# Positions of two max-pass units on 64 rows each, in the last two chunks of an attention and MoE block

### Which function is being tuned?

```python
q = q + pe[None, None]
k = k + pe[None, None]
scores = jnp.einsum('bhtd,bhsd->bhts', q, k) / jnp.sqrt(jnp.asarray(D, q.dtype))   # H = 8, D = 64, T = 2048
scores = jnp.where(causal[None, None], scores, jnp.asarray(-jnp.inf, q.dtype))
probs = jax.nn.softmax(scores, axis=-1)
attn = jnp.einsum('bhts,bhsd->bhtd', probs, v)
...
x = _layernorm(x + attention(x)); x = _layernorm(x + ffn(x))
```

### What was edited?

For units of chunks 2 and 3 (28 of 40 units), the position matmul is taken out of the unit. Behind the key matmuls of two neighbouring units come two position matmuls, one for each unit: the first uses rows 0 to 63 of `q_hi_max` and `pos_hi`, the second rows 64 to 127, and they write to the two PSUM banks. `q_hi_max` holds the high part of q on both halves of the rows; the product of the low part of q with the positions is no longer in the maxima of these chunks. VectorE's code is unchanged: it is told of both units by the two position matmuls.

```diff
+PAIRED_FROM = 2
...
                 pe.matmul(into, a_hi[:, c, r, :], xt_hi[:, ks], start=True, stop=False)
-                pe.matmul(into, q_hi_lo[:, c, r, :], pos_hi[:, ks], start=False, stop=True).then_inc(S["max_scores_ready"], 1)
+                if c < PAIRED_FROM:
+                    pe.matmul(into, q_hi_lo[:, c, r, :], pos_hi[:, ks], start=False, stop=True).then_inc(S["max_scores_ready"], 1)
+
+            def pair_positions(u):
+
+                for side_of, v in enumerate((u, u + 1)):
+                    c, k, r = UNITS[v]
+                    width = UNIT_WIDTHS[v]
+                    rows_used = slice(side_of * D, (side_of + 1) * D)
+                    pe.matmul(max_ps[:, v % 2, 0:width], q_hi_max[rows_used, c, r, :], pos_hi[rows_used, k * CH:k * CH + width],
+                              start=False, stop=True).then_inc(S["max_scores_ready"], 1)
...
                 for u in units:
                     unit_scores(u)
+                    if UNITS[u][0] >= PAIRED_FROM and u % 2:
+                        pair_positions(u - 1)
```

### What does the profiler show before the change?

The page is one execution under the profiler, slowest core; times in us unless marked ns, Lnnn a source line. Parts: engine busy times, 40 slices in busy tenths (PEclk is TensorE's granted clock), DMA queues, the critical chain, the costliest instruction groups (busy, mean ns, idle before and its releaser), DMA issues.

```text
span 150.6 us, 2561 instructions; the slowest of 8 cores (149.4 to 150.6 us)
## 1 busy us (share of the span) xinstructions
PE 137.5 (91%) x836; PEld 116.6 (77%) x836; DVE 111.3 (74%) x283; ACT 71.7 (48%) x167; POOL 70.7 (47%) x69
## 2 busy tenths in 40 slices
PE   6988979899999999999999999999999999989710
PEld 2678758688888888888887899888888899789700
DVE  6297577988986848989868834879999523993983
ACT  3057932439352275453643516355653549538210
POOL 7307864927449833683744523476765550000000
PEclk9999999999999999999999999999999999999985
DMA  4989999910000000000000000000000000000001
GB/s 146 182 118 251 402 214 201 407 59 0 4 0 0 2 0 2 4 0 0 0 4 0 0 0 0 2 4 0 0 0 0 0 4 0 0 7 2 0 0 35
DMA packets 3433, 7.73 MB, mean 51 GB/s; under 512 B 790, under 2 KB 1308, under 8 KB 3420
## 3 DMA queue, kind: packets, MB, share of 16 engines
q1 hardware_dynamic: 3420, 7.57, 19.2%
HBM read 7.43 MB, written 0.13 MB: 50 GB/s over the span
## 4 chain that ended last, share of the span: by engine, by line
PE 75%; DVE 13%; DMA 5%; issue 4%; SPq 1%; DVEq 0%; ACT 0%
PE ps L877 6%; PE ps L867 5%; PE ps L869 5%; PE ps L870 5%; PE ps L868 5%; PE ps L893 5%; PE ps L890 5%; PE ps L845 5%; PE ps L891 5%; PE ps L962 5%; DMA wk<-in_wk 5%; PE ps L846 4%; PE ps L926 3%; PE ps L920 2%; PE ps L899 2%
## 5 line engine op out<-in xcount | busy, mean ns | idle before, releaser
L338 POOL TENSOR_TENSOR probs_lo<-probs,probs_hi 128x512 fp32r<-128x512 f32 (+3 forms) x40 | 46.9, 1172 | 44.9 <-ACT probs_hi L468 38.0
L464 ACT ACTIVATE probs<-ps 128x512 f32<-128x512 f32 (+3 forms) x40 | 21.4, 535 | 51.6 <-PE ps L877 51.4
L584 DVE TENSOR_TENSOR prob_sums<-prob_sums,probs 128x512 f32<-128x512 f32 (+3 forms) x36 | 33.1, 918 | 6.0 <-ACT probs L464 5.1
L468 ACT ACTIVATE probs_hi<-ps 128x512 fp32r<-128x512 f32 (+3 forms) x40 | 21.2, 529 | 0.0
L543 DVE TENSOR_REDUCE part_max<-ps 128x1 f32<-128x512 f32 x24 | 15.5, 684 | 7.0 <-PE ps L846 6.8
L890 PE MATMUL ps<-probs_hi,xr_hi 128*128 128x512 f32 (+3 forms) x40 | 16.1, 403 | 0.0
L845 PE MATMUL ps<-xt_hi,a_hi 128*128 128x512 f32 (+3 forms) x40 | 14.7, 371 | 1.5 <-DVE part_max L543 1.1
L877 PE MATMUL ps<-q_hi_max,pos_lo 68*128 68x512 f32 (+3 forms) x40 | 15.7, 393 | 0.0
L867 PE MATMUL ps<-a_hi,xt_hi 128*128 128x512 f32 (+3 forms) x40 | 15.7, 393 | 0.0
L869 PE MATMUL ps<-a_hi,xt_lo 128*128 128x512 f32 (+3 forms) x40 | 14.6, 366 | 0.0
L893 PE MATMUL ps<-probs_lo,xr_hi 128*128 128x512 f32 (+3 forms) x40 | 14.6, 365 | 0.0
(11 more groups left out here) (175 smaller groups left out, 276.1 us busy)
## 6 DMA issues: line engine op xcount, KB each, us to landing
keys<-in_keys SPq DMA_DIRECT2D x4, 512.0 KB, 11.0
w_ffn<-in_ew SPq DMA_DIRECT2D x2, 768.0 KB, 13.7
x_rows<-in_x_rows SPq DMA_DIRECT2D x4, 256.0 KB, 12.0
query_side<-in_query_side SPq DMA_DIRECT2D x1, 512.0 KB, 3.9
w_ffn<-in_aw SPq DMA_DIRECT2D x2, 256.0 KB, 10.9
wq_rest<-in_wq_rest SPq DMA_DIRECT2D x1, 256.0 KB, 4.1
wk<-in_wk SPq DMA_DIRECT2D x1, 256.0 KB, 6.9
gens<-in_gens SPq DMA_DIRECT2D x1, 256.0 KB, 10.9
```

Source lines behind the costliest of these rows:

```text
L338: pool.tensor_tensor(dst, src, high, ALU.subtract).then_inc(S[signal], 1)
L584: dve.tensor_tensor(sums, sums, new, ALU.add).then_inc(S["sums_added"], 1)
```

### How fast was the old version?

| | before |
|---|---|
| time, median of 3 runs | 152.79 us (152.72 to 152.96) |
| time of the profiled execution | 152.3 us |
| its span, slowest core | 150.6 us (cores 149.4 to 150.6) |
| granted TensorE clock, mean of a core | 0.981 to 0.990 |
| PE busy | 137.5 us, 91% |
| PEld (weight loads) busy | 116.6 us, 77% |
| DVE busy | 111.3 us, 74% |
| ACT busy | 71.7 us, 48% |
| POOL busy | 70.7 us, 47% |
| chain that ended last | PE 75%, DVE 13%, DMA 5%, issue 4% |

### Did it help?

New time over old: 1.0106, so slower.

| | before | after |
|---|---|---|
| time, median of 5 runs | 152.72 us (152.50 to 152.96) | 154.48 us (154.15 to 154.69) |
| ratio | 1 | 1.0106, 95% interval 1.0081 to 1.0131 |
| span of the profiled execution, median core of each die | 149.9 and 150.0 us | 151.9 and 152.1 us |
| PE busy, slowest core | 137.5 us | 139.6 us |
| PEld busy | 116.6 us | 113.4 us |

The kernel became 1.1% slower. PE is busy 2.1 us longer although it has the same number of matmuls to run and two of them may run at a time.

What follows compares the result with a forecast made beforehand. The prediction took TensorE to bound the touched stretch: 14 x 0.35 = 4.9 us for entering and leaving 64 rows, against 2.8 us hidden, about 2.1 us longer. It predicted 154.7 us, range 150.5 to 157.0.

Steps and rivals of the forecast that it cites:

- the sum: Over the 14 pairs: changes of row arrangement add 14 x 0.35 = 4.9 us against 2.8 us saved, about 2.1 us longer.
- TensorE sets the time there: In the stretch touched, PE is busy without a gap, so changes to its stream reach the end nearly in full.
- The overlap saves 2.8 us: In 14 pairs the shorter position matmul is hidden: 0.233 us in ten full pairs, less in diagonal ones, about 2.8 us.
- Leaving costs 0.2 us: Going from a pair's 64-row matmuls back to 128 rows costs about 0.2 us, as though weights are not loaded ahead.
- Entering costs 0.15 us: Going from 128-row matmuls into a pair's 64-row arrangement was estimated at 0.15 us, as a change like leaving.
- VectorE with little room: VectorE hears of a pair's first unit a matmul later; this hides, though 9.27 of 10 us busy leaves little room.
- its 0.06 and 0.175 us: In the two diagonal pairs of each chunk the overlap hides only about 0.06 and 0.175 us, by columns.

### Why the prediction came out near the measured time

**The cause.** The kernel became 1.06% slower (0.81 to 1.31%) because each pair is a visit: the position products of two units of the max pass run side by side on 64 rows each, and for them PE goes from matmuls on 128 rows to matmuls on 64 rows and back. A visit costs 0.37 us of PE's time, while a pair hides at most 0.23 us. The two stages that hold pairs run from one turn of the row maxima to the next, and the numbers are those of one core. The price is shown by a kernel that makes 28 visits with nothing paired: PE was busy 10.35 us longer in these stages than before, 0.37 us a visit. The gain is shown by a kernel that puts both halves of a pair on the same rows, so that they can't run side by side: PE was busy 2.91 us longer than in the changed kernel. So 14 visits cost 5.17 us, less 2.91 us, 2.26 us; in the changed kernel PE was busy 2.30 us longer. Of this 0.39 us went into time in which PE had stood idle; the stages became 1.91 us longer, and the medians differ by 1.76 us. Neither the new order of the matmuls nor the clock is the cause: the same order with all 128 rows took 1.0006 of the time before (0.9982 to 1.0029), and the granted clock was 1.00 in these stages in every kernel.

**How near the sum came.** The forecast put 14 visits at 0.35 us against 2.8 us hidden, 2.1 us longer. On the 152.79 us known then that is 154.9 us, and no step of it gives the 0.2 us less of the forecast of 154.7 us. Against the sum stand 2.30 us of PE's work and 1.76 us of time. That it came so near is in part luck: entering was put too high, leaving too low, and the idle time that took up 0.39 us was not in the sum.

**TensorE sets the time there: right, with a part that did not pass.** The forecast was that what happens to its stream reaches the end nearly in full. The stages with pairs grew by 1.91 us, the stage behind them did not change (45.21 and 45.17 us), and the medians moved by 1.76 us. But PE's work grew by 2.30 us, and 0.39 us of it did not pass. In the stage with the units of chunk 2 the kernel before let PE idle twice while it waited for VectorE: 0.35 us before it turned the maxima and 0.58 us before it made the output weights. After the change these are 0.12 and 0.42 us; a longer stream of matmuls takes up time that was lost anyway.

**The overlap saves 2.8 us: right.** That both halves run side by side was assumed. The trace shows two records of 0.49 us within 0.50 us, and with one half left out altogether the next matmul still came 0.42 us behind the start, against 0.43 us with both. Taking the overlap away, with both halves on the same rows, cost 2.91 us of PE's time and made the stages 2.64 us longer. The Trainium skill says the same on its page "TensorE: Matmul & The Clock Gate", in the part "Packing small matmuls — row/col tiling": it has small matmuls on different tiles of the array run concurrently, with starts about 4 ns apart for tiles of 32 rows. The trace agrees for these two of 64 rows, as far as its 0.01 us can tell.

**Leaving costs 0.2 us: somewhat too little.** This was read from the kernel before, where 64-row matmuls near its start are followed by matmuls on 128 rows that start late and a first group that lasts 1.16 instead of 1.06 us. Behind a full pair the next matmul came 0.43 instead of 0.23 us after the pair's start. The group behind it then needed another 0.05 to 0.10 us, and where it is one of eight matmuls it lasted the very 1.16 us; the forecast had counted both parts as 0.2 us, and they are 0.25 to 0.30 us.

**Entering costs 0.15 us: too much.** It was an estimate by likeness, since the kernel before had no such place without a wait in front of it. The pair started 0.32 us behind the key matmul instead of 0.23 us: 0.09 us. The two misses nearly cancel, by luck: a visit was put at 0.35 us and measures 0.37 us.

**What makes up a visit.** In the weight loads, a matmul on 128 rows has its weights loaded during the matmul ahead of it; a pair's load began only as the pair started, after the load path had stood still for 0.36 us, and so did the load of the first matmul behind the pair (0.24 us). That fits an array that is emptied first and loaded then. The Trainium skill has it on the page "TensorEngine Tiling (Array Packing)", under "Key Properties": "Changing tiling mode (not just tile) drains the TensorE". The trace is in keeping with it, with 0.37 us for the way there and back. How much of this is emptying and how much is the load that is not hidden was not separated.

**VectorE with little room: it had enough.** The forecast named a risk in that VectorE, which takes the row maxima, hears of a pair's first unit later. The same order with all 128 rows took 1.0006 of the time before (0.9982 to 1.0029), with 0.10 us more in one wait for the maxima. VectorE was busy 106.7 us of 153.0 after the change, 111.3 of 150.6 before.

**Diagonal pairs are the worst.** On the diagonal of the causal scores the units are narrower. A pair of 128 and 256 columns hides only about 0.06 us and pays the same visit: from the first key matmul to the value products it takes 1.55 us after the change (76.42 to 77.97) where it took 1.27 us before (74.28 to 75.55). In the trace after (core 4) and before (core 5):

```profile
76.42 0.40 PE L846 MATMUL ps<-xt_hi,a_hi 128*128 128x128 f32 x2
77.97 0.48 PE L901 MATMUL ps<-probs_hi,xr_hi 128*128 128x512 f32 x1
...
74.28 0.22 PE L845 MATMUL ps<-xt_hi,a_hi 128*128 128x128 f32 x1
75.55 0.47 PE L890 MATMUL ps<-probs_hi,xr_hi 128*128 128x512 f32 x1
```

A pair of 512 columns each loses 0.10 us by the same count where four transposes follow it (1.39 against 1.29 us), and 0.15 us where eight products do (1.89 against 1.74 us). The forecast had this in its 0.06 and 0.175 us.

### What carries over to other kernels?

Price a 64-row matmul in a stream of 128-row matmuls as a visit: 0.37 us there and back in this kernel, more than the 0.23 us that a 512-column matmul costs, so one hidden matmul a visit does not pay. By these two numbers I estimate that it takes at least two full hidden matmuls in one visit to come out ahead (2 x 0.23 against 0.37 us), which was not tried here. The larger part of such a price, the way out, can be read before any change is made, wherever the kernel already goes from few rows to all rows: the late start and the longer group behind it. And take off what the longer stream finds of idle time in its own stage: here 0.39 of 2.30 us.

### What did the runs show of the hardware that was not expected?

Fewer rows do not by themselves make a visit. The score pieces of this kernel have a matmul on 68 rows between two on 128, and it keeps the full step: it starts at 58.90 us and the next key matmul at 59.13 us, with its weights loaded ahead. It takes the same `q_hi_max` as the position matmuls of the pairs, so that operand is not what costs the time. A matmul on 64 rows between two on 128 costs PE 0.37 us more than its step.

The group behind a visit pays too, though all its own matmuls are on 128 rows: eight products lasted 1.16 us instead of 1.05 us, and this held in the changed kernel and in the one with only one half of each pair alike.
